# Idle products at the start of the program and in the first units of six local attention layers, with step lists of their own for the first passage

## The chip, the cores and the metric

The kernel runs on the 8 cores of one Trainium2 chip. The metric is the device time of the slowest core in microseconds (us), as a median over runs. The engines of a core are named as in the profile: PE (TensorE), DVE (VectorE), ACT (ScalarE), POOL (GpSimd) and SP (SyncE, which only issues DMAs here). Engines run their own instruction streams and meet at semaphores.

## What is computed

Four batches of 512 tokens with 128 channels pass through four blocks, each a cross attention to 77 context tokens followed by a feed-forward part, with a layernorm ahead of each attention. Two cores share a batch.

```python
x = x + L0_xattn(layernorm(x), ctx, ...)     # 16 heads of 8, masked
x = x + L0_ffn(layernorm(x), ...)            # experts choose tokens
x = x + L1_xattn(layernorm(x), ctx, ...)     # gathered windows of three keys
x = x + L1_ffn(layernorm(x), ...)            # six local attention layers
x = x + L2_xattn(ctx, ctx, layernorm(x), ...)
x = x + L2_ffn(...)                          # eight experts, two per token
x = x + L3_xattn(...)
x = x + L3_ffn(...)                          # convolution, attention, experts
```

`L1_ffn` takes most of the time. Each of its six layers is

```python
q, k, v = split(shift_tokens(x) @ Wqkv[i], 3)   # 16 heads of 64
q, k = rotary(l2norm(q) * qs, l2norm(k) * ks)
x = x + (softmax(q @ k.T + band) @ v) @ Wo[i]   # a window of 32 and the one before
x = x + gelu_ffn(layernorm(shift_tokens(x)))
```

## The kernel before

**The local layers.** `l1f_tensor`, `l1f_scalar`, `l1f_vector` and `l1f_pool` run the six layers on four engines. The tokens are split into two streams of 256, the heads into two groups of 8. A unit `u` is one layer, one stream and one group: 24 pairs (layer, stream), so 6 x 2 x 2 = 24 units, of which 0 and 1 are stream 0 of layer 0, and 2 and 3 are stream 1 of layer 0. A pair of units is one pass, followed by a feed-forward stage of eight parts, F0 to F7 (F0 is the product with Wo, L1027).

**The steps of a unit.** P0 to P3 project q and k of two token tiles (PE L1007, 128x512), ACT squares each (L1101), DVE multiplies by the rotary tables (L1179) and sums the squares (L1182), POOL adds two halves (L1250). P4 and P5 project v, which ACT copies (L1105). R is a square root on ACT (L1094), K0 to K3 scale q and k on POOL (L1257), P6 to P9 transpose them on PE (L1016) and ACT copies the result (L1115). S0 to S3 are scores of four heads each (PE L952 and L959, then maximum and subtraction on DVE, L1137 and L1141), X the exponential on ACT (L1058) and the scaling by the row sum on POOL (L1237), E the row sum on DVE (L1144, L1146), T and C the transposes and the product with v on PE (L969, L986), D the copy of that product on ACT.

**What sets the order.** Each engine walks through a hand-written string of steps. `ORDER` holds one pass for each engine; a step such as `2P0` in pass `i` is step P0 of unit `2 * i + 2`. `steps` unrolls `ORDER` from `i = -2`, so that the pipeline fills by leaving out units below 0, and `END` holds the last stretch.

**Idle products.** `keep_warm(pe, n)` issues `n` products of 128x128 whose result nobody reads (L161). They stand in every layernorm and in some waits. The trace shows two records for each float32 product.

**The start.** SP issues the loads in one queue: X and the layernorm weights first (semaphore `x_loaded`), then six weights of the first attention, the identity, the masks, six loads for the next attention (`l1x_loaded`, the last is IOTA), and the big weights. POOL clears XN (L2031), fills NHALF with -0.5 (L2032) and then waits for the identity. PE waits for `x_loaded` and runs the first layernorm (L117, L122, L129, idle products between them), the q projection (L308) and the scores (L267, L268). DVE writes q (L407), then in `l1x_early_vector` waits for POOL's eighth index step (`a_pre`, the last L737) and compares with IOTA (L720, three times), and then takes the maxima of the scores (L381).

Of the kernel before, what the change touches and what calls it, by code (L numbers as in the profile page):

```python
# [25 lines left out]
P = 128  # L26
# [34 lines left out]
def build(nc, a, out):  # L61

    with ExitStack() as ctx:
        def sb(name, shape, dt=F32):
            return ctx.enter_context(nc.sbuf_tensor(name, shape, dt))

        def sem(name):
            return ctx.enter_context(nc.semaphore(name))

        PS = ctx.enter_context(nc.psum_tensor("PS", [P, 8, 512], F32))  # L70
# [8 lines left out]
        NHALF = sb("NHALF", [P, NT])  # L79
# [25 lines left out]
        pool_const = sem("pool_const")  # L105
# [51 lines left out]
        def keep_warm(pe, n, bank=0):  # L157


            for _ in range(n):  # L160
                pe.matmul(PS[:, bank, 0:P], CENTER, CENTER, start=True, stop=True)  # L161
# [270 lines left out]
        def l0x_pool(pool):  # L432
            pool.memset(XM_VB, 0.0).then_inc(l0_set, 1)
            pool.wait_ge(pool_const, 3)
            ln2_pool(pool, LN_L0X)
            pool.wait_ge(l0_loaded, 16 * 6)
            pool.wait_ge(l0_kv, 1)
            pool.tensor_tensor(XM_KB.rearrange("p (m s) k -> p m s k", s=NQ),
                               XM_K.rearrange("p (m s k) -> p m s k", m=1, s=1).to_broadcast([P, 4, NQ, S2]),
                               HMASK[:, :].rearrange("p (s m o) -> p m s o", s=NQ, o=1).to_broadcast([P, 4, NQ, S2]), ALU.mult).then_inc(l0_kb, 1)  # L440
            l1x_early_pool(pool)
            for i in range(2 * NT - 1):
                t, r = i // 2, slice(8 * (i % 2), 8 * (i % 2) + 8)
                if i % 2 == 0:
                    pool.wait_ge(l0_rc, 3 * t + 3)
                x = XM_L[t][:, r, :]
                pool.tensor_tensor(x, x, along(XM_RS[:, t, r], S2), ALU.mult).then_inc(l0_nrm, 1)
# [114 lines left out]
        def l0f_pool(pool):  # L562
            ln2_pool(pool, LN_L0F)
            pool.memset(F_AFF, 0.0).then_inc(f_rest, 1)
            for i in range(N0):
                if i == 1:
                    pool.wait_ge(f_topk, 4)
                    pool.wait_ge(f_parts, 1)
                    pool.tensor_tensor(F_R0, F_A, F_AB, ALU.subtract).then_inc(f_rest, 1)
                elif i == 3:  # L570
                    pool.wait_ge(f_parts, 3)
                    pool.wait_ge(f_mid, 3)
                    pool.tensor_tensor(F_AB[64:F_ROWS, :], F_R0[64:F_ROWS, :], F_MID, ALU.subtract).then_inc(f_parts, 1)
                    pool.wait_ge(f_parts, 4)
                pool.wait_ge(f_up, i + 1)
                pool.tensor_tensor(F_H[i], F_H[i], F_SG[i % 2], ALU.mult).then_inc(f_mid, 1)
# [212 lines left out]
        def l1x_pool(pool):  # L789
# [14 lines left out]
        UNITS = DEPTH * NS * 2  # L804
# [43 lines left out]
        NJ, NV = 2 * NTS, NTS  # L848
        NP = NJ + NV
# [13 lines left out]
        }  # L863

        END = {
# [15 lines left out]
        }  # L881

        def steps(engine):
            for i in range(-2, UNITS // 2 - 1):
                for step in ORDER[engine].split():
                    yield 2 * i + int(step[0]), step[1], int(step[2:] or 0)
            for step in END[engine].split():
                at = 2 if step[1].isdigit() else 1
                yield int(step[:at]), step[at], int(step[at + 1:] or 0)

        def through_units(engine, attend, project, feed, tail):
            for u, what, n in steps(engine):
# [23 lines left out]
        def proj_bank(j):  # L916
            return PROJ + j % 2
# [4 lines left out]
        def tokens(b):  # L922


            return Y[:, b * (TS + 1):b * (TS + 1) + TS]
# [68 lines left out]

        def l1f_project(pe, u, what, p):
            g, i = u % 2, u // 2
            if p < NP:
                if p == 0:
                    pe.wait_ge(w_qkv[g], 16 * (i // NS) + 16)
                    if i >= NS:  # L1000
                        pe.wait_ge(p_y, 2 * (i - NS) + 3)
                    if u > 0:
                        pe.wait_ge(p_tev, NJ * u)
                elif p >= 2:
                    pe.wait_ge(p_t12, NJ * u + p - 1)
                t, q = (p // 2, p % 2) if p < NJ else (p - NJ, 2)
                pe.matmul(PS[:, proj_bank(p), :], tokens(i % NS)[:, t * P:(t + 1) * P], W_QKV[:, g, q, :], start=True, stop=True).then_inc(p_proj, 1)  # L1007
            j = p - NP
            if 0 <= j < NJ:
                pe.wait_ge(p_qk, NJ * u + j + 1)  # L1010
                if j < 2:
                    pe.wait_ge(p_v, NV * u + j + 1)
                else:
                    pe.wait_ge(p_tev, NJ * u + j - 1)
                for h in range(4):
                    mm = pe.transpose(PS[:, proj_bank(j), h * P:(h + 1) * P], L_QK[j][:, h * P:(h + 1) * P], IDF[:, :])  # L1016
                mm.then_inc(p_turn, 1)
# [1010 lines left out]

        @block.gpsimd
        def _(pool):  # L2030
            pool.memset(XN[:, :], 0.0).then_inc(pool_const, 1)  # L2031
            pool.memset(NHALF[:, :], -0.5).then_inc(pool_const, 1)  # L2032
            pool.wait_ge(const_loaded, 16)
            pool.tensor_copy(IDB[:, :], IDF[:, :]).then_inc(pool_const, 1)
            l0x_pool(pool)
            pool.wait_ge(x_done, 1)
            l0f_pool(pool)
            pool.wait_ge(x_done, 2)
            l1x_pool(pool)
            pool.wait_ge(x_done, 3)  # L2040
            l1f_pool(pool)
            pool.wait_ge(x_done, 11)
            ln2_pool(pool, LN_L3F)
            ln2_pool(pool, LN_N1, TQ)
            ln2_pool(pool, LN_N2, TQ)
# [12 lines left out]

        @block.tensor
        def _(pe):  # L2060
            pe.wait_ge(x_loaded, 16 * 2)
            l0x_tensor(pe)
            pe.wait_ge(x_done, 1)
            l0f_tensor(pe)
            pe.wait_ge(x_done, 2)
            l1x_tensor(pe)
            pe.wait_ge(x_done, 3)
            l1f_tensor(pe)
            pe.wait_ge(x_done, 11)
            l3f_tensor(pe)  # L2070

        @block.vector
        def _(dve):

            dve.wait_ge(pool_const, 1)
            l0x_vector(dve)
            dve.wait_ge(x_done, 1)
            l0f_vector(dve)
            dve.wait_ge(x_done, 2)
            l1x_vector(dve)  # L2080
            dve.wait_ge(x_done, 3)
            l1f_vector(dve)
            dve.wait_ge(x_done, 11)
            l3f_vector(dve)
# [119 lines left out]
```

## Time and profile before

| | |
|---|---|
| median of 3 runs | 845.05 us (844.83 to 845.21) |
| profiled execution, its own time | 845.28 us |
| span of its slowest core (core 5) | 843.5 us |
| spans of the 8 cores | 834.1 to 843.5 us |
| PE busy | 768.2 us (91%) |
| DVE busy | 572.6 us (68%) |
| ACT busy | 519.4 us (62%) |
| POOL busy | 375.0 us (44%) |

The span runs from a core's first instruction to its last; the profiled execution's own time is 1.8 us more. The page is of the slowest core. The trace holds every core, each with its own clock column (the TensorE clock granted, 1.00 for 2.4 GHz and 0.50 for 1.2 GHz).

### The profile page before, as it was taken

Reading aid. Unit: us, or ns where it says so; the run is one execution under the profiler, and the core shown is the slowest. Engines: PE = TensorE matmul, PEld = TensorE weight load, DVE = VectorE, ACT = ScalarE, POOL = GpSimd, SP = SyncE. Lnnn points to the kernel's source line nnn. Section 1 sums busy time; section 2 is a strip of 40 time slices with the busy share of each in tenths; the row PEclk is TensorE's granted clock in tenths of the full one; section 3 lists DMA queues with packets and bytes.
Section 4 is the critical chain, followed back from the end, with each engine's and each line's share of the span. In section 5 each row is a group of like instructions: output and inputs, shape, how many; then the busy total and the mean of one; then the engine's idle time right before and its main releaser. Section 6 shows DMA issues by size and latency. Waiting matters only on the chain.

```text
span 843.5 us, 18500 instructions; the slowest of 8 cores (834.1 to 843.5 us)
## 1 busy us (share of the span) xinstructions
PE 768.2 (91%) x7184; PEld 522.9 (62%) x7184; DVE 572.6 (68%) x1173; ACT 519.4 (62%) x947; POOL 375.0 (44%) x472
## 2 busy tenths in 40 slices
PE   7799898789898989898999899999988999999998
PEld 5484385356565656565656565656666788775677
DVE  2939645688878887888788878887873534338332
ACT  1535412477777777777777777777774556515453
POOL 3406403686666666656575757474741000200000
PEclk9989989899999999999999999999997999999999
DMA  7600000122104210411041113111133100310000
GB/s 179 198 2 0 0 2 0 26 53 82 39 26 114 58 27 27 114 57 28 26 114 58 26 41 100 57 27 55 42 84 127 63 1 1 139 62 1 2 1 6
DMA packets 21553, 43.52 MB, mean 52 GB/s; under 512 B 7677, under 2 KB 10972, under 8 KB 20060
## 3 DMA queue, kind: packets, MB, share of 16 engines
q1 hardware_dynamic: 21468, 42.36, 17.2%
q8 instruction: 57, 0.93, 0.5%
q14 instruction: 28, 0.23, 0.1%
HBM read 31.21 MB, written 0.13 MB: 37 GB/s over the span
## 4 chain that ended last, share of the span: by engine, by line
PE 58%; DVE 17%; ACT 11%; issue 10%; POOL 3%; DMA 0%; ACTq 0%; DVEq 0%; SPq 0%; POOLq 0%
PE PS L1007 11%; PE PS L986 6%; PE PS L1495 5%; PE PS L1506 5%; PE PS L161 4%; DVE ARENA L1179 4%; ACT L1058 3%; PE PS L129 2%; PE PS L1043 2%; PE PS L1016 2%; PE PS L1044 2%; POOL ARENA L1250 2%; PE PS L969 2%; ACT ARENA L1115 2%; DVE ARENA L1144 2%
## 5 line engine op out<-in xcount | busy, mean ns | idle before, releaser
L1250 POOL TENSOR_TENSOR ARENA<-ARENA 128x256 f32<-128x256 f32 x192 | 135.0, 727 | 76.2 <-DVE ARENA L1179 76.2
L1007 PE MATMUL PS<-WQKV,Y 128*128 128x512 f32 x288 | 154.9, 634 | 11.6 <-DVE ARENA L1179 7.5
L145 POOL TENSOR_TENSOR LN_R<-LN_S,NHALF 128x2 f32<-128x2 f32 (+1 forms) x32 | 21.5, 677 | 249.1 <-DVE LN_S L140 249.1
L1179 DVE TENSOR_TENSOR ARENA<-PS,ARENA 128x1024 f32<-128x1024 f32 x96 | 117.2, 1221 | 11.2 <-ACT ARENA L1101 11.1
L1237 POOL TENSOR_TENSOR ARENA<-ARENA 128x384 f32<-128x384 f32 x96 | 78.9, 827 | 66.9 <-DVE ARENA L1146 66.9
L1257 POOL TENSOR_TENSOR ARENA<-ARENA 128x512 f32<-128x512 f32 x96 | 97.1, 1042 | 2.0 <-ACT ARENA L1094 1.1
L1101 ACT ACTIVATE ARENA<-PS 128x512 f32<-128x512 f32 x96 | 57.3, 597 | 58.4 <-PE PS L1007 58.3
L1007 PEld LDWEIGHTS PS<-WQKV,Y 128*128 128x128 f32 x288 | 46.2, 190 | 37.6 <-issue 16.9
L986 PEld LDWEIGHTS PS<-ARENA,MOEW 128*64 128x64 f32 x1536 | 50.2, 141 | 28.6 <-ACT ARENA L1063 27.5
L1526 ACT ACTIVATE ARENA<-PS,M_B 128x256 f32<-128x256 f32 x96 | 45.0, 474 | 36.8 <-PE PS L1495 36.6
L1016 PE MATMUL PS<-IDF,ARENA 128*128 128x128 f32 x384 | 58.2, 285 | 9.6 <-ACT ARENA L1115 6.9
L1063 ACT ACTIVATE ARENA<-PS 128x512 f32<-128x512 f32 x96 | 57.3, 597 | 13.7 <-PE PS L969 13.7
L1137 DVE TENSOR_REDUCE ARENA<-PS 128x4 f32<-128x384 f32 x96 | 51.9, 541 | 19.1 <-PE PS L959 18.2
L1182 DVE TENSOR_REDUCE ARENA<-ARENA 128x8 f32<-128x512 f32 x96 | 64.9, 676 | 0.0
L986 PE MATMUL PS<-ARENA,MOEW 128*64 128x64 f32 x1536 | 56.9, 229 | 8.1 <-ACT ARENA L1063 8.1
L1141 DVE TENSOR_TENSOR ARENA<-PS,ARENA 128x384 f32<-128x384 f32 x96 | 53.6, 558 | 10.1 <-DVE ARENA L1137 0.5
L969 PEld LDWEIGHTS PS<-IDF,ARENA 64*128 64x128 f32 x768 | 31.8, 138 | 44.5 <-issue 41.9
L1144 DVE TENSOR_REDUCE ARENA<-ARENA 128x4 f32<-128x384 f32 x96 | 52.5, 547 | 9.9 <-ACT ARENA L1058 8.5
L1016 PEld LDWEIGHTS PS<-IDF,ARENA 128*128 128x128 f32 x384 | 43.2, 144 | 20.9 <-POOL ARENA L1257 12.9
L1506 PE MATMUL PS<-ARENA,MOEW 128*128 128x256 f32 x192 | 55.6, 379 | 0.7 <-ACT ARENA L1526 0.4
L1115 ACT ACTIVATE ARENA<-PS 128x512 f32<-128x512 f32 x96 | 52.0, 590 | 2.9 <-PE PS L1016 2.7
L959 PE MATMUL PS<-ARENA 64*64 64x96 f32 x1536 | 49.8, 247 | 1.7 <-ACT ARENA L1115 0.8
(339 smaller groups left out, 1538.3 us busy)
## 6 DMA issues: line engine op xcount, KB each, us to landing
WQKV<-L1F_qkv SPq DMA_DIRECT2D x12, 768.0 KB, 4.7
MOEW<-MOEW SPq DMA_DIRECT2D x36, 256.0 KB, 3.3
MOEW<-L2F_w SPq DMA_DIRECT2D x4, 1024.0 KB, 6.9
MOEW<-L3F_w SPq DMA_DIRECT2D x4, 1024.0 KB, 6.0
WO<-L1F_wo SPq DMA_DIRECT2D x6, 512.0 KB
W<-L1F_w SPq DMA_DIRECT2D x6, 341.0 KB
MOEW<-MOEW SPq DMA_DIRECT2D x12, 128.0 KB, 3.2
MOEW<-L0F_g SPq DMA_DIRECT2D x1, 1024.0 KB, 9.5
```

Source lines behind the costliest of these rows:

```text
L986: mm = pe.matmul(PS[half(v), PV_BANK + n, j * TS + t * P + r * QS:j * TS + t * P + (r + 1) * QS], values, L_PK[2 * n + j][:, r, v, t, :], ...
L1007: pe.matmul(PS[:, proj_bank(p), :], tokens(i % NS)[:, t * P:(t + 1) * P], W_QKV[:, g, q, :], start=True, stop=True).then_inc(p_proj, 1)
L1016: mm = pe.transpose(PS[:, proj_bank(j), h * P:(h + 1) * P], L_QK[j][:, h * P:(h + 1) * P], IDF[:, :])
L1063: act.activation(L_PK[n].rearrange("p r v t n -> p r (v t n)"), PS[:, PT_BANK:PT_BANK + 2, 0:2 * NTS * QS], ACT.Copy).then_inc(p_pte, 1)
L1115: act.activation(dst[:, 4 * g:4 * g + 4, t0:t0 + P], src, ACT.Copy).then_inc(p_tev, 1)
L1144: dve.tensor_reduce(L_SM[n].rearrange("p (v t) -> p v t", v=2), seen(n), AX, ALU.add).then_inc(p_inv, 1)
L1179: dve.tensor_tensor(L_T12[p % 2].rearrange("p k (h d) -> p k h d", h=8), raw, both, ALU.mult).then_inc(p_t12, 1)
L1182: dve.tensor_reduce(L_SS[:, 8 * p:8 * p + 8], L_SQ[p % 2].rearrange("p (h d) -> p h d", h=8), AX, ALU.add).then_inc(p_ss, 1)
L1237: pool.tensor_tensor(seen(n), seen(n), by_query(L_RS[n]), ALU.mult).then_inc(p_nrm, 1)
L1250: ins = pool.tensor_tensor(qk[:, :, v, :], t1[:, :, v, :], t2[:, :, 1 - v, :], ALU.add)
L1257: pool.tensor_tensor(qk, qk, along(L_RN[:, 8 * p:8 * p + 8], DH), ALU.mult).then_inc(p_qk, 1)
L1506: pe.matmul(PS[:, ACC_BANKS[e % 2], 0:TS], M_W2[:, e, c, :], M_H[g % NH_RING], start=c == 0, stop=c == NC - 1).then_inc(m_down, 1)
```

## The change

Three things are edited. At the start, POOL fills NHALF before it clears XN, and PE runs six idle products on NHALF as soon as that is done, ahead of its wait for X. In `l1f_project` each of the ten PE steps P0 to P9 of units 0 and 1 is preceded by one idle product, 20 in all, ahead of the step's own waits. And `steps` reads a new table `START` in place of `ORDER` for `i = -2, -1, 0`.

```diff
+        START = {
+            "pe": "0P0 0P1 0P2 0P3 0P4 0P5 0P6 0P7 0P8 0P9 0S0 1P0 1P1 0S1 1P2 1P3 1P4 1P5 0S2 1P6 1P7 0S3 1P8 1P9 0T0 1S0 2P0 0T1 "
...
+            "act": "0P0 0P1 0P2 0P3 0R 0P4 0P5 0P6 0P7 0P8 0P9 1P0 1P1 1P2 1P3 0X0 1R 1P4 1P5 0X1 1P6 1P7 0X2 1P8 1P9 0X3 0T0 2P0 "
...
         def steps(engine):
-            for i in range(-2, UNITS // 2 - 1):
+            for step in START[engine].split():
+                yield absolute(step)
+            for i in range(1, UNITS // 2 - 1):
                 for step in ORDER[engine].split():
...
         def l1f_project(pe, u, what, p):
             g, i = u % 2, u // 2
+            if u < 2 and p < NP + NJ:
+                keep_warm(pe, (1, 1)[u], bank=3)
...
         @block.gpsimd
         def _(pool):
+            pool.memset(NHALF[:, :], -0.5).then_inc(pool_const, 1)
             pool.memset(XN[:, :], 0.0).then_inc(pool_const, 1)
-            pool.memset(NHALF[:, :], -0.5).then_inc(pool_const, 1)
...
         @block.tensor
         def _(pe):
+            pe.wait_ge(pool_const, 1)
+            for _ in range(6):
+                pe.matmul(PS[:, 5, 0:P], NHALF[:, 0:1].to_broadcast([P, P]), NHALF[:, 0:1].to_broadcast([P, P]), start=True, stop=True)
             pe.wait_ge(x_loaded, 16 * 2)
...
-            dve.wait_ge(pool_const, 1)
+            dve.wait_ge(pool_const, 2)
```

The new lists hold the same steps as before. On PE, S1 of unit 0 moves ahead of P2 and P3 of unit 1, and in the third pass P4 of unit 3 moves from behind F1 to ahead of it.

PE at the start of the program, before:

```order
L2059 UNCONDITIONAL_BRANCH
L117 MATMUL PS<-X,LN_W 128x256 x2
L161 MATMUL PS<-LN_W 128x128 x2
L302 MATMUL PS<-CT,L0W 128x77
L303 MATMUL PS<-L0W,CT 77x128
```

and of the change:

```order
L2080 UNCONDITIONAL_BRANCH
L2084 MATMUL PS<-NHALF 128x128 x6
L117 MATMUL PS<-X,LN_W 128x256 x2
L161 MATMUL PS<-LN_W 128x128 x2
L302 MATMUL PS<-CT,L0W 128x77
```

Six products now stand ahead of the first one that needs X.

PE from the end of the layernorm ahead of the local layers, before (L1007 are projections, L1016 the transposes P6 to P9, L952 and L959 one score step):

```order
L161 MATMUL PS<-LN_W 128x128 x4
L1007 MATMUL PS<-WQKV,Y 128x512 x6
L1016 MATMUL PS<-IDF,ARENA 128x128 x16
L952 MATMUL PS<-BANDS,IDB 64x192 x4
L959 MATMUL PS<-ARENA 64x96 x8
L1007 MATMUL PS<-WQKV,Y 128x512 x4
L952 MATMUL PS<-BANDS,IDB 64x192 x4
L959 MATMUL PS<-ARENA 64x96 x8
```

and of the change, from the last transpose of unit 0 on (L1028 and L1037 are the lines that were L1007 and L1016, L971 and L978 those that were L952 and L959):

```order
L1037 MATMUL PS<-IDF,ARENA 128x128 x4
L971 MATMUL PS<-BANDS,IDB 64x192 x4
L978 MATMUL PS<-ARENA 64x96 x8
L161 MATMUL PS<-LN_W 128x128
L1028 MATMUL PS<-WQKV,Y 128x512
L161 MATMUL PS<-LN_W 128x128
L1028 MATMUL PS<-WQKV,Y 128x512
L971 MATMUL PS<-BANDS,IDB 64x192 x4
L978 MATMUL PS<-ARENA 64x96 x8
L161 MATMUL PS<-LN_W 128x128
L1028 MATMUL PS<-WQKV,Y 128x512
```

The second score step of unit 0 moved from behind four projections of unit 1 to behind two, and one idle product stands ahead of each projection.

ACT behind the squares of unit 1, before (L1101 squares, L1094 the root R, L1058 the exponential X, L1105 the copies of v):

```order
L1101 ACTIVATE ARENA<-PS 128x512 x4
L1094 ACTIVATE ARENA<-ARENA 128x32
L1058 ACT_TABLE_LOAD
L1058 ACTIVATE ARENA<-ARENA 128x4x96
L1105 ACTIVATE MOEW<-PS 128x512 x2
```

and of the change (the same lines are now L1122, L1115, L1079 and L1126):

```order
L1122 ACTIVATE ARENA<-PS 128x512 x4
L1079 ACT_TABLE_LOAD
L1079 ACTIVATE ARENA<-ARENA 128x4x96
L1115 ACT_TABLE_LOAD
L1115 ACTIVATE ARENA<-ARENA 128x32
L1126 ACTIVATE MOEW<-PS 128x512 x2
L1079 ACT_TABLE_LOAD
```

The first exponential moved ahead of the root, and two table loads came in with it.

## Rows read from the trace of the kernel before

**Rows 1.** Spans and mean granted clock by core.
```profile
core 4: 835.7 us, clock 0.988
core 5: 843.5 us, clock 0.982
```

**Rows 2.** Page: chain that ended last, share of the span by engine.
```profile
PE 58%; DVE 17%; ACT 11%; issue 10%; POOL 3%; DMA 0%; ACTq 0%; DVEq 0%; SPq 0%; POOLq 0%
```

**Rows 3.** Timeline, TensorE, core 5, start: start us, us, operation, [idle before].
```profile
4.34 2.07 PE L117 MATMUL PS<-X,LN_W 128*128 128x256 f32 x4 [4.34 <-DMA LN_W<-c_ln]
...
13.88 1.92 PE L161 MATMUL PS<-LN_W 128*128 128x128 f32 x8
...
15.59 1.32 PE L308 MATMUL PS<-XN,L0W 128*128 128x512 f32 x2
```

**Rows 4.** Timeline, TensorE, core 4, start.
```profile
3.68 2.08 PE L117 MATMUL PS<-X,LN_W 128*128 128x256 f32 x4 [3.68 <-DMA LN_W<-c_ln]
...
10.73 1.06 PE L161 MATMUL PS<-LN_W 128*128 128x128 f32 x8
...
11.62 1.02 PE L308 MATMUL PS<-XN,L0W 128*128 128x512 f32 x2
```

**Rows 5.** Timeline, GpSimd, core 5, start.
```profile
0.74 0.53 POOL L2031 MEMSET XN<- 128x514 f32 x1 [0.29 <-POOLq L2197]
...
14.86 0.19 POOL L733 CAST ARENA<-PTR_I 128x4 f32<-128x4 int32 x1 [1.17 <-DMA IOTA<-c_iota]
...
17.04 0.23 POOL L737 TENSOR_SCALAR ARENA<-ARENA 128x4 f32<-128x4 f32 x1
```

**Rows 6.** Timeline, VectorE, core 5, start.
```profile
17.93 1.25 DVE L720 TENSOR_TENSOR ARENA<-IOTA,ARENA 128x308 f32<-128x308 f32 x3
...
20.08 1.12 DVE L381 TENSOR_REDUCE ARENA<-PS 128x12 f32<-128x924 f32 x1 [0.90 <-PE PS L268]
```

**Rows 7.** Timeline, VectorE, core 4, start.
```profile
14.84 1.26 DVE L720 TENSOR_TENSOR ARENA<-IOTA,ARENA 128x308 f32<-128x308 f32 x3 [1.07 <-POOL ARENA L737]
16.01 1.11 DVE L381 TENSOR_REDUCE ARENA<-PS 128x12 f32<-128x924 f32 x1
```

**Rows 8.** Windows, core 5: stretch, length, busy by engine, granted clock, DMA share, GB/s.
```profile
40.00:47.00 7.00, 6.76 (x55) 6.00 (x56) 0.70 (x2) 3.33 (x7) 1.65 (x1) 0.51 0.01 2
108.00:115.00 7.00, 7.00 (x32) 6.77 (x32) 0.74 (x3) 1.32 (x4) 1.38 (x2) 0.52 0.00 1
150.00:170.00 20.00, 14.55 (x90) 6.93 (x91) 11.39 (x18) 8.63 (x16) 13.34 (x17) 0.83 0.11 27
```

**Rows 9.** Groups, TensorE, core 5, 141.6 to 173.2 us: busy, mean ns, idle before.
```profile
L1007 PE MATMUL PS<-WQKV,Y 128*128 128x512 f32 x24 | 13.9, 683 | 5.3 <-DVE ARENA L1179 4.7 <-DVE Y L1126 0.6
L1016 PE MATMUL PS<-IDF,ARENA 128*128 128x128 f32 x32 | 6.2, 347 | 2.9 <-POOL ARENA L1257 1.5 <-ACT MOEW L1105 1.1 <-ACT ARENA L1115 0.3
```

**Rows 10.** Timeline, TensorE, core 5, first passage.
```profile
141.70 1.96 PE L1007 MATMUL PS<-WQKV,Y 128*128 128x512 f32 x4 [0.63 <-DVE Y L1126]
...
152.68 3.85 PE L1016 MATMUL PS<-IDF,ARENA 128*128 128x128 f32 x16 [1.54 <-POOL ARENA L1257]
...
188.58 1.12 PE L1016 MATMUL PS<-IDF,ARENA 128*128 128x128 f32 x8 [0.61 <-ACT ARENA L1115]
...
198.24 3.62 PE L1027 MATMUL PS<-ARENA,WO 128*128 128x256 f32 x16
...
202.80 0.70 PE L117 MATMUL PS<-Y,LN_W 128*128 128x256 f32 x2 [0.41 <-DVE Y L1196]
```

**Rows 11.** Timeline, TensorE, core 4, first passage.
```profile
134.11 1.95 PE L1007 MATMUL PS<-WQKV,Y 128*128 128x512 f32 x4 [0.60 <-DVE Y L1126]
...
193.12 3.62 PE L1027 MATMUL PS<-ARENA,WO 128*128 128x256 f32 x16
```

**Rows 12.** Timeline, ScalarE, core 5, first passage.
```profile
167.33 0.23 ACT L1094 ACTIVATE ARENA<-ARENA 128x32 f32<-128x32 f32 x1 [2.52 <-DVE ARENA L1187]
167.57 1.28 ACT L1058 ACT_TABLE_LOAD   x1
```

More of the change, by code:

```diff
@@ L863, in build @@
         }
+        START = {
[11 rows of a table added]
+        }
         END = {
@@ L881, in build, with absolute @@
         }
+        def absolute(step):
+            at = 2 if step[1].isdigit() else 1
+            return int(step[:at]), step[at], int(step[at + 1:] or 0)
         def steps(engine):
-            for i in range(-2, UNITS // 2 - 1):
+            for step in START[engine].split():
+                yield absolute(step)
+            for i in range(1, UNITS // 2 - 1):
                 for step in ORDER[engine].split():
@@ L887, in steps @@
             for step in END[engine].split():
-                at = 2 if step[1].isdigit() else 1
-                yield int(step[:at]), step[at], int(step[at + 1:] or 0)
+                yield absolute(step)
         def through_units(engine, attend, project, feed, tail):
```

9 rows, old and new, of the table START are left out of this document.

## The prediction

> **What bounds the kernel now.** I read the list of cores first. Core 5 is the slowest with 843.5 us, core 4 is 7.8 us shorter [rows 1], though both run the same program on the same shapes. So something other than the instruction list sets the slowest core. The chain that ended last on core 5 is 58% PE [rows 2]: PE's pace matters. The windows then show where PE is slow on core 5: the granted clock is 0.51 from 40 to 47 us, 0.52 from 108 to 115 us, and 0.83 over 150 to 170 us [rows 8]. The last is the lower level (0.50) for (1 - 0.83) / 0.5 x 20 = 6.8 us. These stretches lie in the fill of a stage, not in the steady passes.
>
> Then the start. On core 5 four idle products take 1.92 us at 13.88 us [rows 3], on core 4 they take 1.06 us at 10.73 us [rows 4]: 0.48 and 0.265 us each, the two levels of the clock. PE works without a long pause in both from the landing of the layernorm weights on. Core 4 needs 11.62 - 3.68 = 7.94 us to L308, core 5 needs 15.59 - 4.34 = 11.25 us. The late rise costs core 5 3.3 us.
>
> **The six products at the start.** Nothing holds PE before X lands at 4.34 us (3.68 on core 4). POOL's first memset begins at 0.74 us [rows 5]; with NHALF first, which is 4 columns, I estimate PE's start at 0.9 us. Six products at 0.48 us are 2.9 us, so they end at about 3.8 us. That is inside core 5's wait; on core 4 it would be 0.1 us over, which I drop. PE has then been busy for 3 us more when the layernorm begins, so its clock should rise at least as early as on core 4, and L308 would come at 4.34 + 7.94 = 12.3 us, 3.3 us earlier.
>
> What is late next is the DMA of the constants. DVE's compares with IOTA wait for POOL: on core 4 L720 starts at 14.84 us, released by POOL, and L381 follows at 16.01 us, 1.17 us later [rows 7]. On core 5 POOL itself waited for IOTA until 14.86 us and ended its last index step at 17.04 + 0.23 = 17.27 us [rows 5]. L720 started at 17.93 us and L381 at 20.08 us, the latter after a wait of 0.90 us for PE [rows 6]. With PE 3.3 us earlier and IOTA as late as here, L720 starts at 17.3 and L381 at 18.5 us: 1.6 us gained. With the constants as early as on core 4 the whole 3.3 us are gained. Bounds 1.6 and 3.3 us; I take 3.0, nearer the full gain, since the same program on core 4 had its constants earlier, and the slowest core need not be the one with late constants. From L381 on DVE has nearly no gaps for 15 us and carries the shift forward. **Term: -3.0 us.**
>
> The Trainium skill (TensorE: Matmul & The Clock Gate, Part 1) says that the monitor runs free of the kernel's start, so the moment of the rise differs from run to run, and it puts the ramp's cost under 1% of a typical kernel. The rows agree with both: cores 4 and 5 differ by 3.3 us, 0.4%. By the rule alone the term is only "under 8.4 us".
>
> **The twenty products in the first passage.** At the upper level they are 20 x 0.265 = 5.3 us of PE. From 141.6 to 173.2 us PE waited 5.3 us before projections and 2.9 us before transposes [rows 9], 8.2 us in all, and the products stand ahead of the waits. They do not fall evenly. The first one is exposed: before P0 of unit 0 PE was released only at 141.70 us [rows 10] by the wait ahead of the whole list, so P0 comes 0.265 us later, and DVE, which follows step by step, too: +0.27. The second one behind the first score step is exposed likewise, ahead of P0 of unit 1: +0.27. The others of P1 to P5 stand where DVE is the slower partner.
>
> What they may give is the clock. The 16 records of the transposes of unit 0 took 3.85 us from 152.68 us on, where 8 records later took 1.12 us, released while still waiting for ACT [rows 10]. That is 0.96 us for a transpose step against 0.56. But POOL makes one input at a time, so only the last of the four steps is shortened on the path: -0.40. The slow stretch later falls on projections for which DVE does not wait: 0. Bounds of the clock's part: nothing, if it still falls; and -2.5 us, read from core 4. Its first passage, from P0 to F0, is 193.12 - 134.11 = 59.0 us [rows 11], core 5's is 198.24 - 141.70 = 56.5 us [rows 10]. The slowest core need not be of core 4's kind, so I take -0.40. Bounds of the products' cost: nothing if every one is covered; by the timeline some 12 of the 20 steps had no wait of that length ahead of them, 12 x 0.265 = 3.2 us at the upper level.
>
> **The lists.** On ACT the first exponential moves ahead of the root. The root began at 167.33 us after an idle time of 2.52 us, and a table load is 1.28 us [rows 12]. ACT was free at 167.33 - 2.52 = 164.81 us, so load, exponential and load end at 164.81 + 1.28 + 0.5 + 1.28 = 167.9 us, 0.5 us after the root's old start. POOL's scaling and the transposes start that much later, the first row sum on DVE 1 us or more earlier. They meet at the first score of unit 1; bounds 0 and +0.5, I take +0.1. At the pass's end, the layernorm product waited 0.41 us for DVE [rows 10]; P4 of unit 3 now stands in that gap and is gone from the way of the variance: -0.3 (bounds 0 and -0.4). The other moves exchange steps within the time in which DVE is the slower partner: 0. On SP nothing moves.
>
> **The sum.** -3.0 + 0.27 + 0.27 - 0.40 + 0.1 - 0.3 = -3.06 us, say -3.1. Against the profiled execution's own 845.28 us that is 842.2 us. The median is 0.23 us lower than this execution: 842.0 us.
>
> **The rivals.**
>
> *The late constants hold.* The slowest core is again one whose IOTA lands at 14.9 us. Then the start gives 1.6, not 3.0: 843.4 us. For it: it is the profiled slowest core. Against it: core 4's constants were early.
>
> *The clock falls in the transposes anyway.* The slow stretch began at the transposes behind a wait of 1.54 us [rows 10]. With an idle product in it PE may still idle too much. Then the -0.40 is gone and the transposes of unit 1 may be slow too, two of them on the path at +0.4 each: 842.0 + 1.2 = 843.2 us. The Trainium skill (TensorE: Matmul & The Clock Gate, Part 4) says that transposes do not count as activity as other products do, which speaks for it; the 3.85 us row agrees only in that transposes ran slowly.
>
> *The slow stretches only move.* All later work shifts against the clock's monitor. A core spared now may catch the stretches at 40 and 108 us: from L381 to P0 core 5 took 141.70 - 20.08 = 121.6 us, core 4 134.11 - 16.01 = 118.1 us. That is 3.5 us and takes all the gain: 845.0 us. Against it: core 5 has both already.
>
> *Slower: the products stand in PE's way at the low level.* If the clock is low during the fill, a product is 0.48 us; 12 uncovered ones are 5.8 us; 842.0 + 5.8 = 847.8 us. It needs more than 3.1 + 1.7 = 4.8 us of exposed products, and PE's waits of 8.2 us [rows 9] speak against.
>
> *A larger gain.* The slowest core turns out to be of core 4's kind: -2.5 instead of -0.4: 839.9 us.
>
> **How the numbers follow.** Forecast 842.0 us, chance 0.44, own range 841.0 to 843.0. Late constants 0.14, transposes 0.12, stretches move 0.12, slower 0.08, larger gain 0.10. What a measurement of this kernel can tell from no change is about 0.2%, 1.7 us: 843.4 and 846.7 us are the borders. Faster: 0.44 + 0.10 + 0.10 (transposes) + 0.06 (constants) = 0.70; same: 0.12 + 0.08 + 0.02 = 0.22; slower 0.08. The range leaves out the slower rival and half of the two at its ends: 839.4 to 844.9 us.
>
> **What would show it.** In the profile after: idle products from about 0.9 to 3.8 us; L308 near 12.3 us and four idle products ahead of it at 1.06 us on every core; L381 at 16 to 18.5 us; P0 to F0 56.5 us or less on all cores; the granted clock 1.00 between 150 and 170 us. I am wrong if L308 stays at 15 us, or if L381 does not follow it and some other load holds DVE, or if the spread of the cores grows so that the slowest keeps its time.

## The result and the profile after

The changed kernel takes 864.6 us (median of 4 runs: 860.94, 862.79, 939.54 and 866.41). The kernel before, beside it, takes 845.13 us (844.83 to 849.39, 4 runs). The ratio is 1.0227, 95% interval 1.0181 to 1.0272. Ratios here leave out runs in which one of the chip's two dies (cores 0 to 3 and 4 to 7) as a whole was slower than the other, or which took over 1.5% more than the fastest; of the change that keeps 862.79 and 866.41 us. The forecast was 842.0 us, so this is 22.6 us above it and outside the range.

The list of cores comes first, as for [rows 1]: span and mean granted clock of each core of the changed kernel's profiled execution.

```profile
core 0: 857.4 us, clock 0.956
core 1: 859.2 us, clock 0.951
core 2: 834.5 us, clock 0.990
core 3: 838.7 us, clock 0.986
core 4: 837.2 us, clock 0.986
core 5: 843.4 us, clock 0.984
core 6: 838.3 us, clock 0.984
core 7: 834.0 us, clock 0.990
```

Six cores lie between 834.0 and 843.4 us, where all eight lay before. Two neighbours, 0 and 1, took some 20 us longer, at a clock that no core of the profiled execution of before had (0.982 was the lowest). In the other three runs the cores at such a clock (0.948 to 0.954) were again whole pairs: 0, 1, 6 and 7 in the second, 0, 1, 4 and 5 in the fourth, one pair on each die, so the ratio 1.0227 rests on two programs with such cores; in the third, all of 4 to 7 stood at a mean of 0.81, with 933 to 938 us.

The page of the changed kernel (core 1): its head, the busy row, the row of granted clocks in 40 slices, and the chain that ended last, by engine, as in [rows 2].

```profile
span 859.2 us, 18606 instructions; the slowest of 8 cores (834.0 to 859.2 us)
PE 792.3 (92%) x7236; PEld 540.6 (63%) x7236; DVE 572.7 (67%) x1173; ACT 522.4 (61%) x949; POOL 375.0 (44%) x472
PEclk9999999999999999999999999999988888877899
PE 59%; DVE 16%; issue 10%; ACT 9%; POOL 4%; DMA 0%; SPq 0%; ACTq 0%; DVEq 0%; POOLq 0%
```

DVE and POOL are busy as long as before (572.6 and 375.0 us), ACT 3 us longer. PE is busy 24.1 us longer; its 52 additional records are the idle products, at most 2.93 + 20 x 0.38 = 10.5 us. The clock row falls to 8 and 7 from the thirtieth slice on, far behind everything that the change touches.

**Where the 25 us arise.** Windows of core 1 and of core 2, which had no such stretch: from, to, length, busy time of PE, PE's loads, DVE, ACT and POOL with counts, granted clock, DMA share, GB/s. Core 1 of the changed kernel:

```profile
640.00:648.00 8.00, 6.92 (x61) 5.81 (x62) 1.75 (x6) 2.76 (x5) 0.69 (x1) 1.00 0.74 253
648.00:806.00 158.00, 154.88 (x805) 115.39 (x804) 66.64 (x168) 74.11 (x148) 8.07 (x13) 0.79 0.08 28
808.00:814.00 6.00, 5.80 (x48) 4.33 (x48) 2.34 (x3) 0.38 (x1) 0.00 (x0) 1.00 0.00 0
```

and core 2:

```profile
648.00:806.00 158.00, 152.10 (x960) 115.90 (x961) 73.92 (x188) 83.48 (x172) 9.12 (x15) 1.00 0.08 28
```

From 648 to 806 us core 1 ran at 0.79 on average (0.81 but for 10 us at the lower level), core 2 at 1.00. 0.81 of 2.4 GHz is 1.95 GHz, neither of the two levels that the trace of before had. Core 1 got through 805 of PE's records, core 2 through 960. One group of each in that window, the experts' second products (busy, mean ns), core 1 and then core 2:

```profile
L1527 PE MATMUL PS<-ARENA,MOEW 128*128 128x256 f32 x128 | 43.8, 437 | 0.0
```

```profile
L1527 PE MATMUL PS<-ARENA,MOEW 128*128 128x256 f32 x142 | 41.3, 379 | 0.4 <-ACT ARENA L1547 0.4
```

The same product takes 437 ns against 379 ns. There is one product with Wo for each of the 12 pairs of layer and stream. From the start of the twelfth to the end, core 1 needs 859.2 - 642.65 = 216.5 us and core 2 834.5 - 643.14 = 191.4 us: 25.1 us. That is the whole of the difference between the two cores. Up to that product core 1 was 0.5 us ahead of core 2, and 9.5 us ahead of core 5 of before (652.14 us).

**The places that the change touches.** PE at the start of core 2 and of core 5 of the changed kernel, as in [rows 3, 4] (start us, busy us, group, idle before it and its releaser). Core 2:

```profile
0.89 2.93 PE L2084 MATMUL PS<-NHALF 128*128 128x128 f32 x12 [0.89 <-POOL NHALF L2052]
4.25 2.08 PE L117 MATMUL PS<-X,LN_W 128*128 128x256 f32 x4 [0.43 <-DMA LN_W<-c_ln]
...
10.96 1.06 PE L161 MATMUL PS<-LN_W 128*128 128x128 f32 x8
11.85 1.02 PE L308 MATMUL PS<-XN,L0W 128*128 128x512 f32 x2
```

and core 5:

```profile
0.89 2.93 PE L2084 MATMUL PS<-NHALF 128*128 128x128 f32 x12 [0.89 <-POOL NHALF L2052]
4.49 2.07 PE L117 MATMUL PS<-X,LN_W 128*128 128x256 f32 x4 [0.67 <-DMA LN_W<-c_ln]
...
14.03 1.91 PE L161 MATMUL PS<-LN_W 128*128 128x128 f32 x8
15.73 1.18 PE L308 MATMUL PS<-XN,L0W 128*128 128x512 f32 x2
```

The six products run from 0.89 to 3.82 us, as forecast. On six cores the four idle products ahead of L308 then take the short time of 1.06 us, on core 1 1.30 us, and L308 starts at 11.45 to 12.99 us; on core 5 they still take 1.91 us and L308 stays at 15.73 us. DVE's next steps on core 2 and on core 5, as in [rows 6, 7]:

```profile
15.01 1.26 DVE L720 TENSOR_TENSOR ARENA<-IOTA,ARENA 128x308 f32<-128x308 f32 x3 [1.01 <-POOL ARENA L737]
16.18 1.11 DVE L381 TENSOR_REDUCE ARENA<-PS 128x12 f32<-128x924 f32 x1
```

```profile
17.93 1.25 DVE L720 TENSOR_TENSOR ARENA<-IOTA,ARENA 128x308 f32<-128x308 f32 x3
20.09 1.12 DVE L381 TENSOR_REDUCE ARENA<-PS 128x12 f32<-128x924 f32 x1 [0.90 <-PE PS L268]
```

With PE early, L720 waits for POOL's last index step and L381 follows 1.17 us behind, on six of the eight cores: the wait that the prediction named as the next one. On cores 1 and 5 L381 waits 0.90 us for PE.

What stands ahead of P0 of unit 0, on core 5 before (P0 itself is in [rows 10], at 141.70 us) and of the changed kernel. The copy is the last thing that P0 waits for:

```profile
141.44 0.15 DVE L1129 COPY Y<-Y 64x1 f32<-64x1 f32 x1
```

```profile
141.39 0.15 DVE L1150 COPY Y<-Y 64x1 f32<-64x1 f32 x1
141.69 0.46 PE L161 MATMUL PS<-LN_W 128*128 128x128 f32 x2 [0.67 <-DVE Y L1150]
141.98 1.02 PE L1028 MATMUL PS<-WQKV,Y 128*128 128x512 f32 x2
```

From the start of the copy to P0 are 0.26 us before and 0.59 us now, and the same to 0.01 us on the other cores: the first idle product is paid for.

PE of core 5 in the transposes of unit 0 and at the first product with Wo, as in [rows 10]:

```profile
152.89 0.66 PE L1037 MATMUL PS<-IDF,ARENA 128*128 128x128 f32 x4 [1.32 <-POOL ARENA L1278]
153.38 0.39 PE L161 MATMUL PS<-LN_W 128*128 128x128 f32 x2
153.89 0.66 PE L1037 MATMUL PS<-IDF,ARENA 128*128 128x128 f32 x4
...
197.37 1.46 PE L1048 MATMUL PS<-ARENA,WO 128*128 128x256 f32 x6
```

A transpose step takes 0.66 us instead of 0.96 us, one step per microsecond, set by POOL. The windows of core 5, as in [rows 8]:

```profile
40.00:47.00 7.00, 6.76 (x55) 6.00 (x56) 0.70 (x2) 3.34 (x7) 1.66 (x1) 0.52 0.01 2
108.00:115.00 7.00, 7.00 (x32) 6.76 (x31) 0.74 (x3) 1.32 (x4) 1.38 (x2) 0.51 0.00 1
140.00:170.00 30.00, 23.04 (x150) 13.55 (x148) 20.13 (x33) 15.08 (x23) 18.47 (x25) 1.00 0.07 18
617.00:645.00 28.00, 23.68 (x339) 18.25 (x338) 18.67 (x50) 16.15 (x32) 10.52 (x13) 0.86 0.43 131
```

The slow stretch of the first passage is gone, those at 40 and 108 us are not. The passage from P0 to the first product with Wo is 55.38 to 55.42 us on all eight cores, where it was 56.54 to 59.01 us. It starts behind the first idle product and so leaves its 0.33 us out. Part of the gain is returned at the end of the local layers: from the first to the last product with Wo the cores took 452.17 us on average before and 454.94 us now. The place is a stretch at the lower level just ahead of the last of these products. Core 4 from 631 us on, of the changed kernel:

```profile
631.00:645.00 14.00, 12.68 (x98) 8.79 (x98) 3.47 (x10) 3.34 (x9) 1.69 (x3) 0.51 0.04 6
```

and of the kernel before:

```profile
631.00:645.00 14.00, 11.19 (x118) 8.35 (x118) 4.58 (x15) 6.15 (x15) 2.59 (x4) 0.88 0.09 19
```

### The profile page after: what moved, and what is told of

Its sections match the earlier page's. It is cut to its first block, busy times and chain, and to the rows that moved or that the text cites. A ratio compares the mean times of both kernels' runs of the same rounds, so it can differ in the third digit from the quotient of the medians.

```text
span 859.2 us, 18606 instructions; the slowest of 8 cores (834.0 to 859.2 us)
## 1 busy us (share of the span) xinstructions
PE 792.3 (92%) x7236; PEld 540.6 (63%) x7236; DVE 572.7 (67%) x1173; ACT 522.4 (61%) x949; POOL 375.0 (44%) x472
## 4 chain that ended last, share of the span: by engine, by line
PE 59%; DVE 16%; issue 10%; ACT 9%; POOL 4%; DMA 0%; SPq 0%; ACTq 0%; DVEq 0%; POOLq 0%
PE PS L1028 11%; PE PS L1005 6%; PE PS L1516 6%; PE PS L1527 5%; PE PS L161 4%; DVE ARENA L1200 4%; ACT L1079 2%; PE PS L129 2%; PE PS L1064 2%; PE PS L988 2%; PE PS L1065 2%; PE PS L1798 2%; POOL ARENA L1271 2%; PE PS L1037 2%; PE PS L1767 2%
## 5 line engine op out<-in xcount | busy, mean ns | idle before, releaser
L1028 PE MATMUL PS<-WQKV,Y 128*128 128x512 f32 x288 | 154.1, 629 | 9.2 <-DVE ARENA L1200 5.8
L1122 ACT ACTIVATE ARENA<-PS 128x512 f32<-128x512 f32 x96 | 57.4, 598 | 58.2 <-PE PS L1028 58.2
L1084 ACT ACTIVATE ARENA<-PS 128x512 f32<-128x512 f32 x96 | 57.3, 597 | 13.3 <-PE PS L988 13.2
L1037 PE MATMUL PS<-IDF,ARENA 128*128 128x128 f32 x384 | 57.3, 280 | 8.2 <-ACT ARENA L1136 6.3
L1028 PEld LDWEIGHTS PS<-WQKV,Y 128*128 128x128 f32 x288 | 45.6, 189 | 29.3 <-issue 15.5
L1527 PE MATMUL PS<-ARENA,MOEW 128*128 128x256 f32 x192 | 62.3, 419 | 0.2 <-DVE ARENA L1615 0.2
L161 PEld LDWEIGHTS PS<-LN_W 128*128 128x128 f32 x366 | 50.1, 203 | 10.9 <-issue 8.9
L161 PE MATMUL PS<-LN_W 128*128 128x128 f32 x366 | 55.2, 292 | 0.7 <-DVE Y L1150 0.7
L1037 PEld LDWEIGHTS PS<-IDF,ARENA 128*128 128x128 f32 x384 | 42.2, 141 | 18.6 <-POOL ARENA L1278 11.3
```

Source lines behind the costliest of these rows:

```text
L1084: act.activation(L_PK[n].rearrange("p r v t n -> p r (v t n)"), PS[:, PT_BANK:PT_BANK + 2, 0:2 * NTS * QS], ACT.Copy).then_inc(p_pte, 1)
L1122: act.activation(L_SQ[p % 2], PS[:, proj_bank(p), :], ACT.Square).then_inc(p_sq, 1)
L1527: pe.matmul(PS[:, ACC_BANKS[e % 2], 0:TS], M_W2[:, e, c, :], M_H[g % NH_RING], start=c == 0, stop=c == NC - 1).then_inc(m_down, 1)
```

## The experiments

The questions: did the change bring the 0.81 level, by one of its parts, or does it come to any kernel of this program; what sets it off; and what are the parts worth where it stays away. I count a pair of cores (0 and 1, 2 and 3, 4 and 5, 6 and 7) as hit when one of its clocks is under 0.975. In the profiled executions both cores of a hit pair always had the level; of the 83 hit pairs of the kernel before, 6 had only one core under that mark (0.971 to 0.974), which need not be the same thing. No program with both cores of a pair under it took less than 853.2 us.

**The change again**, in two sets of runs with the kernel before beside it, without any edit:

> The changed kernel once more, against the kernel before. Theory A (the change itself brings the third clock level of 0.81 on pairs of cores from the expert stage on, because its cores reach that stage closer together): again 860 to 866 us, with one or two pairs of neighbouring cores (0 and 1, 6 and 7, ...) near 859 us at a mean granted clock near 0.95 and the others at 832 to 844 us. Theory B (a state of that chip in that hour, not of the kernel): 840 to 844 us, as forecast, with no core near 0.95, or the kernel before shows such pairs as well.

> The changed kernel a third time. Theory B (the level of 0.81 belongs to chip and moment): the kernel before beside it shows as many pairs of cores near a mean clock of 0.95 as the changed one, and on cores without it the changed kernel is 2 to 2.5 us shorter; if this chip does not grant the level at all, 842 us against 845 us. Theory A (the change makes it): pairs near 0.95 in the changed kernel only, 860 us against 845 us.

Measured: 861.78 us (854.46 to 864.38, 6 runs) beside 865.75 us (849.41 to 915.41, 7 runs) of the kernel before, then 861.17 us (844.84 to 878.87, 8 runs) beside 865.79 us (845.09 to 939.86, 20 runs). So the kernel before has the 0.81 level as well. The run of 945.52 us, on the second chip, had a pair at 0.811 with 940.4 and 943.7 us, so that case isn't the change's either. On the chip of these two sets 50 of its 108 pairs were hit (46%), and 24 of 56 of the change (43%). On a second chip it was 33 of 140 pairs of the kernel before (24%). The first comparison had 7 of 16 pairs of the change hit. Of the kernel before, the cores of one of the four executions are known, with none of 4 pairs hit; the other three, at 844.83 to 849.39 us, lie below every program with a hit pair, so I take it as 0 of 16. That difference did not come back in any later comparison. Windows of core 6 in the first of the two:

```profile
58.00:64.00 6.00, 6.00 (x15) 2.64 (x15) 5.73 (x13) 4.76 (x9) 5.71 (x5) 1.00 0.01 1
64.00:222.00 158.00, 148.91 (x913) 91.73 (x913) 99.34 (x188) 72.84 (x128) 70.82 (x83) 0.81 0.08 23
225.00:230.00 5.00, 4.64 (x55) 2.28 (x53) 4.83 (x8) 3.18 (x6) 2.13 (x3) 1.00 0.01 3
```

Here the level begins with the experts of block 0 and lasts 158 us, into the local layers, and then goes though PE is as busy as before (4.64 of 5 us). Core 6 ended at 852.7 us, its pair's other core at 849.6, the other six at 832.7 to 839.4: a hit this early costs some 14 us. One in the experts of block 2 costs 22 to 25 us: from the twelfth product with Wo to the end, the cores hit there take 213.5 to 216.5 us in all traces, and the others 191.3 to 191.5 us but for two (193.7 and 195.4 us).

**The parts alone.** The start:

```diff
-            pool.memset(XN[:, :], 0.0).then_inc(pool_const, 1)
             pool.memset(NHALF[:, :], -0.5).then_inc(pool_const, 1)
+            pool.memset(XN[:, :], 0.0).then_inc(pool_const, 1)
...
+            pe.wait_ge(pool_const, 1)
+            for _ in range(6):
+                pe.matmul(PS[:, 5, 0:P], NHALF[:, 0:1].to_broadcast([P, P]), NHALF[:, 0:1].to_broadcast([P, P]), start=True, stop=True)
...
```

> The kernel before with the six idle products at the start and the two memsets exchanged, nothing else. Own estimate: the projection of the first attention 3.3 us earlier where the clock rose late, the slowest core 2 to 3 us shorter, 842 to 843 us. Theory A: the start takes away much of what sets the cores apart, so some pairs meet the third level: near 860 us in part of the runs. Theory B: 842 to 843 us.

The products of the passage, with the lists of before:

```diff
             g, i = u % 2, u // 2
+            if u < 2 and p < NP + NJ:
+                keep_warm(pe, (1, 1)[u], bank=3)
```

> The kernel before with the 20 idle products of units 0 and 1, nothing else. Theory A: the first passage becomes alike on all cores (55.4 to 56.5 us), but the start stays scattered by 9 us, so no or few pairs meet the third level: 843 to 846 us. If the third level comes from the added matmuls as such, near 860 us. Theory B: 843 to 846 us.

The lists, without any product:

```diff
+        START = {
...
         def steps(engine):
-            for i in range(-2, UNITS // 2 - 1):
+            for step in START[engine].split():
+                yield absolute(step)
+            for i in range(1, UNITS // 2 - 1):
```

> The kernel before with the new step lists alone, no idle product. First passage 0 to 0.5 us shorter, slow clock stretches at 150 to 170 us as before: 844.5 to 845.3 us under both theories, no core near 0.95.

Measured: start 871.34 us (861.2 to 881.22, 4 runs, 9 of 16 pairs hit), products 865.69 us (842.42 to 867.52, 4 runs, 4 of 16), lists 864.75 us (844.56 to 885.2, 5 runs, 5 of 20). No part is free of the level and none is needed for it. The times of these runs therefore say nothing of the parts. The traces do. Passage from P0 to the first product with Wo, on cores that no 0.81 stretch overlaps there:

| | passage, us |
|---|---|
| before | 56.54 to 59.01 |
| products alone | 56.55 to 56.56 on four cores, 58.06 to 58.09 on four |
| lists alone | 55.31 to 57.90 |
| products and lists | 55.38 to 55.42 (one core of one trace 56.03) |

The lists take the shortest passage from 56.54 to 55.4 us. The products leave the shortest as it is; what they cost is the 0.33 us ahead of it. The lower level of the clock (0.50) goes only with both (it stays for 3.4 us on the one core at 56.03 us). Without either it lay in the passage on all eight cores, for 3.4 to 10.2 us, and with the lists alone again so; with the products alone it is gone on four cores, and on the other four it lasts 3.4 us. Windows of core 3 with the lists alone:

```profile
140.00:170.00 30.00, 23.01 (x160) 11.44 (x160) 19.69 (x33) 18.16 (x29) 20.68 (x26) 0.83 0.16 40
```

of core 0 with the products alone, with one of its transpose steps of unit 1 (L1018 is the line that was L1016; a step at the upper level takes 0.66 us):

```profile
140.00:170.00 30.00, 23.95 (x191) 15.15 (x192) 18.93 (x33) 14.95 (x27) 20.06 (x25) 0.94 0.16 40
...
164.20 1.06 PE L1018 MATMUL PS<-IDF,ARENA 128*128 128x128 f32 x4
```

and of core 1 with lists and products (the last experiment below):

```profile
140.00:170.00 30.00, 23.65 (x195) 14.51 (x196) 21.19 (x35) 18.39 (x30) 21.60 (x27) 1.00 0.16 40
```

More than half of what the lists give shows on DVE. The first row sum of unit 0 and the first multiplication by the rotary tables of unit 2, core 5 before:

```profile
169.42 0.55 DVE L1144 TENSOR_REDUCE ARENA<-ARENA 128x4 f32<-128x384 f32 x1 [1.13 <-ACT ARENA L1058]
...
176.21 1.22 DVE L1179 TENSOR_TENSOR ARENA<-PS,ARENA 128x1024 f32<-128x1024 f32 x1
```

and core 5 with the lists alone:

```profile
167.77 0.54 DVE L1163 TENSOR_REDUCE ARENA<-ARENA 128x4 f32<-128x384 f32 x1
...
175.25 1.22 DVE L1198 TENSOR_TENSOR ARENA<-PS,ARENA 128x1024 f32<-128x1024 f32 x1
```

DVE's wait for the first exponential is gone. Counted from P0 (141.70 and 141.44 us) the multiplication comes at 34.51 us before and at 33.81 us with the lists, 0.7 us earlier. The rest of the 1.1 us arises behind it.

**One part undone.** The change without its start, and the change with the old lists:

```diff
+            pool.memset(XN[:, :], 0.0).then_inc(pool_const, 1)
             pool.memset(NHALF[:, :], -0.5).then_inc(pool_const, 1)
-            pool.memset(XN[:, :], 0.0).then_inc(pool_const, 1)
...
-            pe.wait_ge(pool_const, 1)
-            for _ in range(6):
-                pe.matmul(PS[:, 5, 0:P], NHALF[:, 0:1].to_broadcast([P, P]), NHALF[:, 0:1].to_broadcast([P, P]), start=True, stop=True)
...
```

> The changed kernel without the six idle products at the start and with the memsets in their old order. On undisturbed cores: the first passage 55.4 us as in the change, the start as in the kernel before, so the slowest undisturbed core near 844 us; mean over undisturbed cores near 838.5 us.

```diff
-            for step in START[engine].split():
-                yield absolute(step)
-            for i in range(1, UNITS // 2 - 1):
+            for i in range(-2, UNITS // 2 - 1):
```

> Start products and the 20 idle products with the old step lists. On undisturbed cores: first passage 56.2 to 56.8 us on all cores if the lists bring the second half of the gain there, 55.4 us if the products alone do; slowest undisturbed core 842 to 843 us.

Measured: 860.77 us (845.1 to 885.92, 10 runs, 13 of 40 pairs hit; ratio 1.0054, 0.988 to 1.0229) and 885.18 us (860.23 to 911.97, 3 runs, 7 of 12). The level comes with either. The second trace holds it at both places on core 2:

```profile
66.00:222.00 156.00, 145.74 (x856) 90.29 (x858) 94.66 (x178) 64.64 (x118) 66.08 (x79) 0.79 0.06 16
224.00:230.00 6.00, 6.00 (x60) 4.67 (x58) 4.17 (x11) 5.39 (x11) 2.66 (x4) 0.97 0.48 164
...
673.00:829.00 156.00, 152.89 (x791) 113.82 (x791) 66.30 (x167) 72.59 (x146) 8.06 (x13) 0.79 0.09 30
831.00:850.00 19.00, 18.16 (x130) 14.11 (x130) 6.00 (x17) 5.84 (x16) 1.06 (x2) 1.00 0.00 1
```

Core 2 ended at 883.4 us: two hits, two prices.

**Zero weights in the expert stages.** The level begins where the experts begin, so these five kernels put zeros in place of the expert weights of blocks 0, 2 and 3 (the experts' outputs are left out in effect; instructions, sizes and transfers stay). The change, twice:

```diff
-        "L0F_g": v["L0_ffn_Wg"].transpose(1, 0, 2).reshape(P, 8, 2, P),
+        "L0F_g": np.zeros((P, 8, 2, P), f),
...
-            ("_gw", v[g]), ("_gb", v[gb][None, :]), ("_w1", v[w1].transpose(1, 0, 2).reshape(P, 8, 4, P)),
+            ("_gw", v[g]), ("_gb", v[gb][None, :]), ("_w1", np.zeros((P, 8, 4, P), f)),
```

> The changed kernel with the weights of the expert products of L0, L2 and L3 replaced by zeros (the input of those products is left out, the instructions are all there). If the level of 0.81 is a limit on current drawn by dense products with real operands: no pair near 0.95, 840 to 843 us, on a chip where the changed kernel shows such pairs. If it is a matter of timing or activity alone: as many pairs as in the changed kernel.

> The changed kernel with expert weights of zero, again: 841 to 842 us, 3 us under the kernel before with zero weights; the forecast of 842.0 against 845.05 us would hold where the level of 0.81 does not come in. If the change is worth nothing on clear cores, 844 to 845 us.

The same zeros in the kernel before, in the kernel with the start alone, and in the change without its start:

```diff
+        "L0F_g": np.zeros((P, 8, 2, P), f),
+        "L0F_u": np.zeros((P, 8, 2, P), f),
+        "L0F_d": np.zeros((P, 8, 2, P), f),
...
```

> The kernel before with expert weights of zero (the operands of the expert products are left out, no instruction is). If the level of 0.81 hangs on those operands and not on the change: few pairs near 0.95, and a median of 845 us, what the kernel before had in its first three runs. If the change with zero weights was quick for another reason, this one stays near 865 us.

> Kernel before with the six products at the start, expert weights of zero: passage from P0 to F0 56.5 to 59 us by core. If the start carries most of the gain (my sum: 3.0 of 3.1 us): 842 to 842.5 us. If the passage does: 844 us.

> The 20 products and the lists without the start, expert weights of zero: passage 55.4 us on every core. My sum gives this part 0.1 us: 844.8 us. By the traces since, the passage is 1.1 us shorter on the latest cores: 843.5 to 844 us.

| kernel, zero expert weights | us, median (all) | runs | pairs hit | ratio to before, interval |
|---|---|---|---|---|
| change | 842.32 (840.85 to 863.31) | 8 | 2 of 32 | 0.996 (0.994 to 0.998) |
| change | 844.08 (841.37 to 863.37) | 13 | 2 of 52 | 0.9966 (0.9948 to 0.9984) |
| before | 849.3 (843.38 to 866.17) | 14 | 8 of 56 | 0.9997 (0.997 to 1.0024) |
| start alone | 844.95 (840.59 to 864.06) | 11 | 1 of 44 | 0.9973 (0.9951 to 0.9994) |
| passage alone | 845.12 (841.76 to 927.03) | 11 | 4 of 44 | 0.9974 (0.9955 to 0.9994) |

17 of 228 pairs are hit, against 83 of 248 of the kernel before with its own weights in these sets of runs. These totals mix kernels and chips. Like against like there are two: the change on one chip has 2 of 32 with zeros and 14 of 32 without (by programs 2 of 8 and 7 of 8), which is clear of chance; the kernel before on the other has 8 of 56 with zeros and 33 of 140 without, which is not (counted by programs, 7 of 14 and 16 of 35). No instruction differs, so at least in the change the values of the operands matter. The kernel before beside the first row is the one at 865.79 us; beside the other four it took 849.18 us (843.12 to 945.52, 35 runs).

These runs also tell what the change is worth when no pair is hit. Medians of the runs without a hit pair: before 846.06 us (24 runs), before with zeros 845.92 us (7), change with zeros 842.98 us (17), start alone with zeros 844.93 us (10), passage alone with zeros 845.00 us (8). Zeros by themselves move nothing (846.06 and 845.92). The change is worth 842.98 - 845.92 = -2.9 us (resampled 95%: -4.5 to -1.0). Six of its 17 runs are from the other chip; on the chip of the other kernels alone it is 843.43 - 845.92 = -2.5 us (-4.2 to -0.4). Each half is worth about -1 us, which these runs don't tell from nothing (-2.4 to +0.2 and -2.2 to +0.3). With its own weights the change had one such run in 18: 844.84 us. Cores of pairs not hit say the same: 839.5 us on average before (standard error 0.2), 837.2 us for the change with its own weights (0.4) and 836.9 us with zeros (0.2).

## Why the prediction was wrong

**The step that failed is the last one**: "against the profiled execution's own 845.28 us that is 842.2 us. The median is 0.23 us lower than this execution: 842.0 us". It carries a saving in one undisturbed execution over to the median of the slowest core, and gives no room to a clock that is slower than both levels seen. All eight cores of the execution behind [rows 1] were undisturbed, and by their times so were the three runs shown; that was chance, as only 24 of the 62 later programs of this kernel had no hit. With a hit in 24 to 46% of pairs and four pairs in a program, a program is often hit somewhere: 22 of 27 runs of the kernel before on the first chip, 16 of 35 on the second. A hit costs 14 to 25 us and no part of the sum is larger than 3 us. The median is then set by the hits, for either kernel. The prediction's last sign of being wrong did come: the spread of the cores grew, from 9.4 to 25.2 us.

**The rivals.** None had this mechanism. The slower one, products in PE's way, gave 847.8 us and is refuted: products alone leave the shortest passage at 56.55 us and cost 0.33 us ahead of it.

**The start, -3.0 us forecast.** The products run as forecast, but the clock's rise does not follow from them on every core. Over six traces without start products (48 cores) L308 starts at 13.65 us on average, and after 13.5 us on 26 cores; over eight traces with them (64 cores) at 12.38 us, and late on 10. At L381, where the shift reaches DVE, the averages are 18.36 and 17.20 us: -1.2 us. The term was oversized twice: "its clock should rise at least as early as on core 4" failed on one core in six, and on most of the others POOL's index steps hold L720, the bound of 1.6 us that I had moved away from. All eight cores of the changed kernel began the products at 0.89 us, yet core 5 was still slow at 15.73 us and the others not. The Trainium skill (TensorE: Matmul & The Clock Gate, Part 1) says that the monitor runs free of the kernel's start; the trace agrees in that the same start gave different moments of the rise.

**The exposed products, +0.54 us forecast.** Of the two terms of 0.27 us one came. The first product moved P0 by 0.33 us against the copy ahead of it, and DVE's first multiplication by 0.27 us, on every core without an early hit in every trace with the products. The second did not: from P0 on the passage is 56.55 us with products and 56.54 us without, so the product ahead of P0 of unit 1 and the others hid in waits that the steps had anyway.

**The clock in the first passage, -0.40 us forecast, bounds 0 and -2.5.** The stretch at the lower level is gone from 140 to 170 us on every core of the changed kernel. The prediction put this down to the products, and that is half of it. With the products alone, one ahead of each transpose step, the clock still fell at the transposes of unit 1 on four of eight cores, at a price of 58.06 - 56.55 = 1.5 us: there the rival in which it falls anyway came true. The Trainium skill (TensorE: Matmul & The Clock Gate, Part 4) says that transposes do not count as activity as other products do; the slow step at 164.20 us agrees, but doesn't single the transposes out, as PE also waited just ahead of them. Cleared by products and lists together, the stretch gives nothing on the cores that had 56.5 us and up to 59.01 - 56.54 = 2.5 us on those that had 59.0 us.

**The lists, -0.2 us forecast in two terms.** They are worth 56.54 - 55.40 = 1.1 us, at either end of the range of cores. The root's side was read rightly: the exponential and the two table loads end at 167.6 us on core 5, where I had 167.9 us. The other side was mis-sized. The prediction had both meet at +0.1 us; but DVE had waited 1.13 us for the exponential, and by the first multiplication of unit 2 it is 0.7 us ahead. The rest falls into the moves that I had called an exchange without a price. Which of them gives it was not separated.

**Not in the sum: what is given back.** The last stretch of the lower level, ahead of the twelfth product with Wo, is longer after the change. Between the first and the last product with Wo lie 454.94, 454.38 and 453.38 us on average in three traces of the change, 452.17, 453.06 and 451.14 us in two of before and one of the start alone. The time follows the clock: over the cores of all traces without a hit it is 450.5 to 450.7 us where no stretch of the lower level lies there, and 455.6 to 456.0 us where 17 us of it do. The rival of stretches that only move was thus partly right, by 1 to 3 us, at a place I had not named. Which part of the change lengthens the stretch is not shown; the lists alone have 453.50 us.

**The total.** Two traces of each kernel without a hit, all cores, in means (expert weights of zero in both of the change and in one of before): L381 comes at 18.45 us before and 17.06 us after (-1.4), from there to P0 take 118.96 and 118.58 us (-0.4, the first product's +0.33 within it), the passage 57.70 and 55.40 us (-2.3), then to the last product with Wo 452.62 and 453.88 us (+1.3), and from there to the end 191.3 us in both. The sum is -2.8 us: 839.1 and 836.3 us. In programs without a hit the slowest core gains 2.9 us, where 3.1 were forecast. That this agrees is partly luck: the start was sized too large, the passage too small and for the wrong reason, and the loss at the end left out.

## What to carry to other kernels

Look at each core's mean clock in every run, not only in the profiled one, before a difference in the slowest core's time is put down to an edit; a few undisturbed runs of the kernel before don't show what share of its programs is disturbed. Compare edits of a few microseconds in programs, or cores, that the disturbance has spared, and by one stretch of the trace at a time. A stretch that a change clears of the lower clock may lengthen another one later, so the sum has to be followed to the end.

## What the runs showed of the hardware

**A third level of TensorE's clock, on pairs of cores.** The granted clock 0.81 (1.95 GHz) came on cores 0 and 1, 2 and 3, 4 and 5 or 6 and 7, both in every profiled case, and began within an expert stage: at 61.9 to 66.2 us, or at 646.2 to 647.8 us and, on pairs that an earlier hit had made late, at 667 to 672 us. It lasted 158 to 160 us in each of the twelve cases, with short parts at the lower level within it, and ended while PE stayed as busy as before. The Trainium skill (TensorE: Matmul & The Clock Gate, Part 1, "Seeing it yourself") describes a limiter of the peak current that takes a whole die to 13/16 of the clock, 1.95 GHz, once three of its cores run dense products, holds while the load lasts, and is never set off by zero operands. The level agrees to the digit. That hits were rarer with zero expert weights agrees too. In the rest the runs differ from it, and they decide: here single pairs had it beside pairs at 1.00 in the same stage, it ended under load, and with zero expert weights 17 of 228 pairs were still hit (operands outside those weights were not zero).

**Hits went with cores that arrive together.** In the nine profiled executions with real weights, a pair entered an expert stage 72 times. When its two cores did so within 1.6 us of each other, each by its own span's clock, 12 of 24 entries were hit; when further apart, 0 of 48. This is a correlation. The spans' starts aren't known to be aligned between cores, the mark of 1.6 us was read from the same data, and cores staggered by hand were not tried. That a change shifts the share of hits by making cores more alike, as this one does in the passage, stays open; the counts (43% against 46% on one chip) don't show it.
